# VectorE's order in a two-layer kernel: first codes in two transfers, W1's shift sooner, three deltas moved, last output piece by VectorE

**Trace summary.** How to read it: one execution, slowest core, us unless ns; L and a number is a source line. 1 busy time by engine, 2 the same in 40 slices (tenths; PEclk the granted TensorE clock), 3 DMA queues, 4 the chain that set the end, 5 groups by cost and what they waited for, 6 DMA issues and landing times.

```text
span 65.3 us, 898 instructions
## 1 busy us (share of the span) xinstructions
PE 61.4 (94%) x308; PEld 50.4 (77%) x308; DVE 44.9 (69%) x100; ACT 26.2 (40%) x50; POOL 10.4 (16%) x26
## 2 busy tenths in 40 slices
PE   2999999999999999999999999999999999999930
PEld 1336888899999888888888888888888888888920
DVE  1059989994799999999966999999999520000000
ACT  5330587797333100630089328300003306944720
POOL 5000353898000000000019403200000000000000
PEclk9999999999999999999999999999999999999999
DMA  0799999999999999999992000000000000694462
GB/s 0 228 349 251 400 397 413 424 447 426 416 442 406 419 424 426 416 447 421 416 406 100 0 0 10 0 0 0 0 0 0 0 0 0 247 383 173 161 241 80
DMA packets 4035, 15.30 MB, mean 234 GB/s; under 512 B 576, under 2 KB 960, under 8 KB 3008
## 3 DMA queue, kind: packets, MB, share of 16 engines
q1 hardware_dynamic: 4032, 15.26, 59.0%
HBM read 13.16 MB, written 2.10 MB: 234 GB/s over the span
## 4 chain that ended last, share of the span: by engine, by line
PE 94%; ACT 1%; issue 0%; DVE 0%
PE bank L496 21%; PE bank L498 21%; PE bank L497 21%; PE bank L519 11%; PE bank L536 5%; PE bank L539 5%; PE bank L575 3%; PE bank L571 3%; PE bank L567 3%; PE bank L526 1%; ACT xw L334 1%; DVE zeros L436 0%
## 5 line engine op out<-in xcount | busy, mean ns | idle before, releaser
L381 DVE SCALAR_TENSOR_TENSOR w<-wq,wcoef,w 128x512 f32<-128x512 int32 x32 | 21.8, 745 | 0.3 <-DMA wq<-wq_t 0.2
L496 PE MATMUL bank<-act_hi,w_hi 128*128 128x512 f32 (+1 forms) x56 | 21.3, 380 | 0.0
L498 PE MATMUL bank<-act_hi,w_lo 128*128 128x512 f32 (+1 forms) x56 | 21.0, 375 | 0.0
L497 PE MATMUL bank<-act_lo,w_hi 128*128 128x512 f32 (+1 forms) x56 | 20.9, 374 | 0.0
L498 PEld LDWEIGHTS bank<-act_hi,w_lo 128*128 128x128 f32 x56 | 10.5, 188 | 1.9
L496 PEld LDWEIGHTS bank<-act_hi,w_hi 128*128 128x128 f32 x56 | 10.5, 188 | 1.8
L497 PEld LDWEIGHTS bank<-act_lo,w_hi 128*128 128x128 f32 x56 | 10.6, 189 | 1.8
L334 ACT ACTIVATE xw<-bank,b 128x512 f32<-128x512 f32 (+1 forms) x9 | 5.7, 640 | 5.6 <-PE bank L498 5.6
L285 ACT CAST act_hi<-bank 128x512 fp32r<-128x512 f32 x8 | 4.6, 593 | 7.1 <-PE bank L498 6.9
L289 ACT CAST w_hi<-w 128x512 fp32r<-128x512 f32 x4 | 2.5, 625 | 9.3 <-DVE w L381 9.3
L427 DVE TENSOR_TENSOR act_lo<-bank,act_hi 128x512 fp32r<-128x512 f32 x8 | 5.1, 685 | 1.1 <-ACT act_hi L285 1.1
(11 more groups left out here) (71 smaller groups left out, 66.5 us busy)
## 6 DMA issues: line engine op xcount, KB each, us to landing
wq<-wq_t SPq DMA_DIRECT2D x8, 1024.0 KB, 14.9
out_t<-xw SPq DMA_DIRECT2D x7, 256.0 KB, 2.0
xw<-xw_t SPq DMA_DIRECT2D x3, 512.0 KB, 6.1
x<-x_t SPq DMA_DIRECT2D x2, 512.0 KB, 8.5
w<-w_t SPq DMA_DIRECT2D x2, 512.0 KB, 14.0
agbe<-agbe_t SPq DMA_DIRECT2D x1, 528.0 KB, 7.8
xw<-x0k_t SPq DMA_DIRECT2D x1, 320.0 KB, 3.1
out_t<-xw SPq DMA_DIRECT2D x2, 128.0 KB, 1.8
```

The lines of the kernel that those rows point to most:

```text
L381: nc.vector.scalar_tensor_tensor(w1[:, q, c], wq[:, j % WQ_SLOTS, i % 2, c], wcoef[:, i:i + 1], w1[:, q, c], ALU.mult, ALU.add).then_inc(d ...
L496: nc.tensor.matmul(dst, w_hi, a_hi, start=first, stop=False)
L497: nc.tensor.matmul(dst, w_hi, a_lo, start=False, stop=False)
L498: return nc.tensor.matmul(dst, w_lo, a_hi, start=False, stop=last)
```

**Starting point.**

| what | us |
|---|---|
| median of 3 runs | 68.14 |
| lowest and highest run | 67.95, 68.4 |
| the profiled execution's own time | 67.13 |
| its span in the profile | 65.3 |
| TensorE (PE) busy | 61.4 (94% of the span) |
| VectorE (DVE) busy | 44.9 (69%) |
| ScalarE (ACT) busy | 26.2 (40%) |

**Reference program.**

```python
def _L0_cond_ref(x, language_ids, W, Wr, A, B):
    base = jnp.einsum('btd,od->bto', x, W)
    logits = jnp.einsum('btd,ed->bte', x, Wr) + 5.0 * one_hot(language_ids)[:, None, :]
    topw, topi = jax.lax.top_k(logits, 2)
    weights = jax.nn.softmax(topw, axis=-1)
    gates = jnp.sum(one_hot(topi, 8) * weights[..., None], axis=-2)
    h = jnp.einsum('btd,erd->bter', x, A)
    return base + 2.0 * jnp.einsum('bter,bte,eor->bto', h, gates, B)

def _L1_cond_ref(x, weight, bias, scale, wq, wscale, wzp, bq, bscale, bzp):
    dW = jnp.einsum('i,ijk->jk', scale * wscale, wq) + jnp.dot(scale, wzp)
    db = jnp.einsum('i,ij->j', scale * bscale, bq) + jnp.dot(scale, bzp)
    return jnp.einsum('bsi,oi->bso', x, weight + dW) + bias + db

x = x + _L0_cond_ref(x, ...)
x = x + _L1_cond_ref(x, ...)
```

**Modification.** The first transfer of codes becomes two, one for each matrix, with a semaphore each. ScalarE adds the shift to the first half of W1 after one evacuation instead of two. VectorE does one delta (k = 0, i = 3) ahead of routing instead of behind it; its partner (k = 1, i = 3) stays behind routing. Two deltas of row block 2 move from behind y's first four low parts to either side of the first of them. The last output piece, 256 columns, gets its bias from VectorE instead of ScalarE, with a semaphore of its own.

```diff
--- before.py
+++ after.py
@@ -119,6 +119,7 @@
         agbe_in = sem("agbe_in")
         x1_in = [sem(f"x1_in{j}") for j in range(2)]
         w1_in = [sem(f"w1_in{q}") for q in range(PAIRS)]
+        wq_first_in = [sem(f"wq_first_in{i}") for i in range(2)]
         wq_in = [sem(f"wq_in{j}") for j in range(WQ_PIECES)]
         small_in = sem("small_in")
         out_stored = sem("out_stored")
@@ -150,6 +151,7 @@
         y_lo = sem("y_lo")
         dw = [sem(f"dw{k}") for k in range(KC)]
         w1_lo1_s = sem("w1_lo1_s")
+        last_out_s = sem("last_out_s")
         dve_step = sem("dve_step")
 
 
@@ -182,6 +184,11 @@
 
                     for k in range(2):
                         sp.wait_ge(dw[k], 2 * (j - WQ_SLOTS + 1))
+                if j == 0:
+
+                    for i in range(2):
+                        sp.dma_start(wq[:, 0, i, :], wq_t[0, :, i, :]).then_inc(wq_first_in[i], 16)
+                    return
                 sp.dma_start(wq[:, j % WQ_SLOTS, :, :], wq_t[j]).then_inc(wq_in[j], 16)
 
 
@@ -198,7 +205,10 @@
                 for j in range(q * QUADS, (q + 1) * QUADS):
                     load_wq(j)
             for n, (h, o, c) in enumerate(OUT_PIECES):
-                sp.wait_ge(out_s, n + 1)
+                if n < len(OUT_PIECES) - 1:
+                    sp.wait_ge(out_s, n + 1)
+                else:
+                    sp.wait_ge(last_out_s, 1)
                 sp.dma_start(out_t[h, o, :, c], xw[:, o, h, c]).then_inc(out_stored, 16)
             sp.wait_ge(out_stored, 16 * len(OUT_PIECES))
 
@@ -306,10 +316,9 @@
                 act.wait_ge(x1_in[k // 2], 16)
                 split_x(1, k)
             evacuate(0)
-            evacuate(1)
             act.wait_ge(shift_s, 1)
             add_shift(0)
-            for n in range(2, TILES):
+            for n in range(1, TILES):
                 evacuate(n)
             act.wait_ge(gap_s, 1)
             for j, sign in ((0, -1.0), (1, 1.0)):
@@ -328,7 +337,8 @@
             split_w1(2)
             split_w1(3)
             act.wait_ge(b1_s, 1)
-            for n, (h, o, c) in enumerate(OUT_PIECES):
+
+            for n, (h, o, c) in enumerate(OUT_PIECES[:-1]):
                 act.wait_ge(l1_mm, n + 1)
                 b = L1_BANK[h][o] if n < LAST_PIECE else LAST_BANK[n - LAST_PIECE]
                 nc.scalar.activation(xw[:, o, h, c], bank[b][:, 0:c.stop - c.start], ACT.Identity,
@@ -375,7 +385,7 @@
             def add_delta(k, i):
                 q, j = k // 2, (k // 2) * QUADS + i // 2
                 c = slice((k % 2) * D, (k % 2 + 1) * D)
-                dve.wait_ge(wq_in[j], 16)
+                dve.wait_ge(wq_in[j] if j else wq_first_in[i], 16)
                 if i:
                     dve.wait_ge(dw[k], i)
                 nc.vector.scalar_tensor_tensor(w1[:, q, c], wq[:, j % WQ_SLOTS, i % 2, c], wcoef[:, i:i + 1],
@@ -464,19 +474,21 @@
             dve.wait_ge(wcoef_s, 1)
             for i in range(3):
                 add_pair(0, i)
+            add_delta(0, 3)
             route()
-            for i in range(3, 5):
-                add_pair(0, i)
+            add_delta(1, 3)
+            add_pair(0, 4)
             hgT_low(0)
             for i in range(5, NW):
                 add_pair(0, i)
-            for n in range(KC):
+
+            dve.wait_ge(w1_shifted, PAIRS)
+            add_delta(2, 0)
+            y_low(0)
+            add_delta(2, 1)
+            for n in range(1, KC):
                 y_low(n)
             hgT_low(1)
-            dve.wait_ge(w1_shifted, PAIRS)
-
-            add_delta(2, 0)
-            add_delta(2, 1)
             add_delta(3, 0)
             add_delta(2, 2)
             for n in range(KC, 2 * KC):
@@ -489,6 +501,11 @@
             w1_low(2)
             add_delta(3, NW - 1)
             w1_low(3)
+            h, o, c = OUT_PIECES[-1]
+            dve.wait_ge(b1_s, 1)
+            dve.wait_ge(l1_mm, len(OUT_PIECES))
+            nc.vector.tensor_scalar(xw[:, o, h, c], bank[LAST_BANK[1]][:, 0:TH // 2],
+                                    b1[:, o:o + 1], None, ALU.add).then_inc(last_out_s, 1)
 
         @block.tensor
         def _(pe):
```

**Outcome.** New time over old: 1.0191, so slower.

The changed kernel takes 68.92 us (median of 6 runs, 68.38 to 69.34), the kernel before 68.05 us beside it (6 runs, 67.91 to 68.4): a ratio of 1.0191 with a 95% interval of 1.0135 to 1.0247. It is slower, by 0.87 us from median to median (1.3%). Ratios take only the quicker runs of each kernel, and on the chip of the last four experiments that puts even the unchanged kernel at 1.011, so medians of all runs are compared there.

What follows compares the result with a forecast made beforehand. TensorE was taken to bound the kernel; the tail's saving gave 68.14 - 0.15 = 68.0 us. A lightly weighed gain of up to 0.7 us from VectorE's lead made it 67.8 us, range 67.1 to 68.5 us.

Steps and rivals of the forecast that it cites:

- The step that failed: VectorE around y's first low part: two moved deltas fill the 0.46 us ahead of it and some like gaps behind.
- The tail: Last 256-column piece on VectorE: about 0.35 us against ScalarE's 0.47 us, saving 0.1 to 0.15 us before the last store.
- The longer timed runs: Timed runs about 1 us longer than profiled; if partly TensorE standing for W1's low part, up to 0.7 us back.
- a lead of VectorE on W1's low part for row block 2: Low part for k = 2, ended at 50.62 us: coming sooner gains nothing, as TensorE wanted it only at 50.84 us.
- The lead of about 1 us: W1's low part for k = 2 on VectorE, ended at 50.62 us before, comes about 1 us sooner.
- The delta ahead of routing: One more VectorE delta, some 0.7 us, before routing; about 1 us of slack before the transposes pays for it.
- the way to a slower kernel that the prediction named: VectorE later in timed runs, so the delta ahead of routing makes the transposes wait some 0.5 us: 68.5 us.
- The split of the first transfer: VectorE's early waits, 1.08 and 0.17 us: half transfer and earlier shift together take perhaps 0.6 us off.

Runs made afterwards that it cites:

- the last four experiments: Changed kernel with first codes in one transfer, 68.81 us; kernel before with them in two, 68.08 us; kernel before unedited, 68.13 us; changed kernel unedited, 69.02 us.

**Why the prediction was wrong.**

The prediction was 68.0 us by the sum and 67.8 us as the likeliest time, within 67.1 to 68.5 us; the kernel took 68.92 us, on the slower side.

**The main cause.** A delta is one VectorE operation that adds scaled codes to W1. The delta for row block 2 and matrix 1, moved between the first and second low part of y (the activations that layer 1 takes in), came to run beside the GpSimd operations that make the low part of W1's first half, and took 1.79 us instead of 0.75 us. The low part of the second half's gated inputs, four places on in VectorE's list, was done at 39.05 us, where TensorE was free for it from about 38.66 us, and TensorE's remaining work shifted by 0.58 us. Three runs show it. With that delta alone put behind the gated inputs' low part, or with GpSimd made to wait until the delta was done, the delta took 0.74 us and the stretch from the transposes to the last matmul was 36.36 us, as before the change. With the two deltas moved in the kernel before and nothing else changed, the delta took 1.80 us and the stretch 36.94 us.

**Why the two slow each other.** The delta reads the codes and W1 from SBUF, and GpSimd's subtraction reads W1 and its high part from SBUF; the low parts of y, which read one operand from a bank, ran beside the same GpSimd operations at 0.68 to 0.69 us. The delta finished 0.55 us after GpSimd's first operation, and GpSimd's second took 1.75 us instead of about 1.3 us. The Trainium skill, page "SBUF — State Buffer", section "Who interferes with whom", says that a VectorE instruction with two SBUF inputs contends with a GpSimd instruction that reads SBUF, that one with at most one SBUF input outside the two-port modes does not, and that the shared port pair is an exclusive lock for which issue order decides who blocks. The traces agree: 1.79 us against 0.74 us for the delta with and without the overlap, 0.68 to 0.69 us for the low parts in either case. That it is this port pair and nothing else was not tested by a run.

**The step that failed.** The prediction took the gap ahead of y's first low part, and the gaps behind it, as free time of VectorE that two moved deltas of their usual price would fill, and booked the move at nothing. It had no term for what the delta costs beside GpSimd: 1.04 us more for the delta, 0.58 us on TensorE's path. The gaps were there, but GpSimd ran behind y's first low part from 34.05 to 36.59 us, as the profile before shows, with y's second low part beside it at its usual length:

```profile
34.49 0.69 DVE L427 TENSOR_TENSOR act_lo<-bank,act_hi 128x512 fp32r<-128x512 f32 x1 [0.32 <-ACT act_hi L285]
...
34.05 2.54 POOL L251 TENSOR_TENSOR w_lo<-w,w_hi 128x512 fp32r<-128x512 f32 x2 [17.67 <-ACT w_hi L289]
```

The same profile showed earlier on that such a meeting costs time when VectorE reads both operands from SBUF. One subtraction of this kind, for the low parts of layer 0's weights, ran three times, at 0.69, 0.99 and 0.68 us, each time beside a GpSimd operation:

```profile
7.92 0.69 DVE L353 TENSOR_TENSOR w_lo<-xw,w_hi 128x512 fp32r<-128x512 f32 x1
...
9.61 0.99 DVE L353 TENSOR_TENSOR w_lo<-xw,w_hi 128x512 fp32r<-128x512 f32 x1
...
11.12 0.68 DVE L353 TENSOR_TENSOR w_lo<-xw,w_hi 128x512 fp32r<-128x512 f32 x1
...
8.31 0.61 POOL L245 TENSOR_TENSOR xw<-xw,ident 128x128 f32<-128x128 f32 x1 [1.12 <-DMA xw<-xw_t]
...
9.58 0.47 POOL L245 TENSOR_TENSOR xw<-xw,ident 128x128 f32<-128x128 f32 x1 [0.66 <-DMA xw<-xw_t]
...
11.13 0.72 POOL L217 TENSOR_TENSOR wcoef<-small 128x8 f32<-128x8 f32 x1 [1.09 <-DMA small<-small_t]
```

At 9.6 us GpSimd had begun first, by 0.03 us, and VectorE's operation was the long one. In the other two VectorE had begun first and kept its time, and GpSimd's operation was the longer one: 0.61 us against 0.47 us for the same operation, and 0.72 us against 0.22 us in the profile with the one delta put back.

**The tail was sized with the wrong sign.** The last output piece, 256 columns, gets its bias from VectorE instead of ScalarE. It was expected to take about 0.35 us there, and so to save 0.1 to 0.15 us. It took 0.48 us against 0.47 us, and began 0.39 us instead of 0.31 us after the start of the last matmul: 0.09 us lost. Half of the time for 512 columns (0.69 us) was not the price of 256 columns.

**The longer timed runs were misread.** The timed runs of the kernel before were 1 us longer than its profiled one, and the prediction gave some weight to TensorE standing there for W1's low part. A second profile of the unchanged kernel, with a span of 66.0 instead of 65.3 us, showed where 0.7 us of that lay in one longer run: TensorE stood 0.58 us near 8 us for the inputs of layer 0's second block, the first transposes began 0.72 us later, and from there to the last matmul the two profiles have the same length, 36.36 us. There was nothing in that stretch for VectorE's order to win back.

**What held, and what held in part.** That a lead of VectorE on W1's low part for row block 2 is worth nothing held: TensorE did not stand for it in either kernel. The lead of about 1 us did not come. Counted from the first transposes, that low part ended after 24.56 us before and 24.65 us after the change, and its slack grew from 0.22 to 0.71 us only because TensorE came later. With the one delta put back it ended after 24.06 us, and with GpSimd later after 24.05 us, so that the change brings some 0.5 us of lead without the overlap, and the overlap took all of it. The delta ahead of routing is paid by slack, as predicted: the gated half was done near 26.1 us and the transposes began at 26.83 us without a wait; with that delta put back the stretch behind them was 36.94 us all the same. So the way to a slower kernel that the prediction named, transposes held up by this delta, was not the one that came. The split of the first transfer alone left the time at 68.08 us, beside 68.08 us.

**What stays open.** The stall (0.58 us) and the tail (0.09 us) make 0.67 us of the 0.87 us. The start of the products of layer 0's second block ranges from 7.71 to 8.61 us over ten profiles of the two kernels and their variants, and that scatter is larger than what is left. Late inputs are not all of it: in the profile of the kernel before with the two deltas moved, the inputs were at ScalarE by 6.41 us, but the first block's matmuls began 0.43 us apart until about 6.7 us instead of 0.23 us, and the second block began at 8.29 us. The scatter may also be why the two kernels without the stall were still 0.58 and 0.67 us above the kernel before on their chip, by medians of four runs; that was not settled. Whole times there separate the kernels poorly: 68.01 and 68.10 us without the stall, 68.17 us (the delta ahead of routing put back) and 68.52 us (the two deltas moved in the kernel before) with it. So the 0.58 us and their cause rest on the traces.

**What to carry to other kernels.**

Before an operation is moved into idle time of VectorE, look at what GpSimd does in that stretch: an operation of 0.75 us with both operands in SBUF took 1.79 us beside GpSimd, while those that read a bank kept their time. Fill such a gap with work that reads a bank, or move GpSimd's work away first. Where the start of a kernel scatters from run to run, compare stretches between two fixed points of the busiest engine: 36.36 and 36.94 us, from the first transposes to the last matmul, told apart what medians of runs that spread over 0.7 us did not.

**What the runs showed of the hardware.**

A wait of TensorE of 0.44 us (38.66 to 39.10 us) shifted the matmuls behind it by 0.58 us: of the other 0.14 us, 0.11 us came right behind the wait, where the first matmul took 0.50 us instead of 0.39 us and the next began 0.34 us after it instead of 0.23 us. VectorE started on the last piece 0.39 us after the start of the last matmul in each of the six profiles with that piece on VectorE, ScalarE after 0.31 to 0.32 us in the other four. ScalarE began on the inputs of layer 0's second block, asked for at 1.64 to 1.65 us, anywhere from 6.41 to 7.94 us.
